# Mixing in a new order of stages, and the statistics of the scan's output made in the scan

## The edit

In the scan, VectorE makes four `bn_stats` and ScalarE one sum of absolute values for each output tile, and they are stored as 25 numbers for each token. The mixing loads these instead of making them from `delta_out`. The stages of the mixing stand in a new order with longer lags (up to 5 where it was 3), with deeper buffers. The factor of the gate is no longer made with a power on GpSimd: `1/sqrt(ss + eps*64*(1+e)^2)` is made by an exp with another bias, a square and an add on VectorE, a `Sqrt` on ScalarE and a reciprocal on VectorE. TensorE's list is cut into smaller stages.

```diff
 # scan, VectorE: after each output tile
+            def moments(g, q):
+                def f(n, j):
+                    if g == 0 and q == 0 and n >= TPS:
+                        dve.wait_ge(ds_out[j], (n - j) * 32)
+                    dve.wait_ge(o_taken[g], NQ * n + q + 1)
+                    for h in range(H):
+                        ins = v.bn_stats(ds[:, j, g, q, 0, 6 * h:6 * h + 6], o[:, j % 2, g, q, DV * h:DV * h + DV])
+                    ins.then_inc(o_summed, 1)
+                return f
...
-                           (0, invert(2 * q)), (0, mask(1, q)), (0, rest(1, q)), (0, state(0, q)), (0, outputs(0, q)),
-                           (0, invert(2 * q + 1))]
+                           (0, invert(2 * q)), (late, moments(0, (q - 1) % NQ)), (0, mask(1, q)), (0, rest(1, q)), (0, state(0, q)),
+                           (0, outputs(0, q)), (0, invert(2 * q + 1)), (late, moments(1, (q - 1) % NQ))]
 # scan, ScalarE
+                    s_.activation(junk[:, g, :], o[:, j % 2, g, q, :], ACT.Abs,
+                                  accum_out=ds[:, j, g, q, 0, 6 * H:6 * H + 1]).then_inc(o_abs, 1)
...
-                stages += [(late, state(1, (q - 1) % NQ)), (0, values(0, q)), (0, state(0, q)), (0, values(1, q))]
+                stages += [(late, state(1, (q - 1) % NQ)), (late, absolute(0, (q - 1) % NQ)), (0, values(0, q)),
+                           (0, state(0, q)), (late, absolute(1, (q - 1) % NQ)), (0, values(1, q))]
 # mixing: the lists of stages
 # GpSimd
-            pipeline(pool, B, [(1, value_features), (0, static_gate), (0, moments_in), (2, scale_heads), (1, moments_out)], 4)
+            pipeline(pool, B, [(2, value_features), (0, static_gate), (1, moments_in), (3, moments_out), (4, scale_heads)], 4)
 # VectorE
-            pipeline(dve, B, [(0, stats(0)), (2, features2), (0, stats(1)), (1, logits), (0, stats(2)), (0, stats(3)),
-                              (1, weights), (2, gate), (1, combine), (0, features), (1, combine_rest), (3, finish)], 4)
+            pipeline(dve, B, [(3, stats_out), (0, stats(SHORT)), (2, logits), (4, gate), (0, stats(VAL)), (1, features),
+                              (0, stats(LONG)), (2, weights), (4, gate_factor), (3, features2), (5, finish), (2, combine)], 4)
 # ScalarE
-            pipeline(act, B, [(3, take_of), (2, take_fo), (0, absolute(0)), (2, gelu2), (1, exp_logits), (2, exp_gate),
-                              (0, absolute(1)), (0, norms), (0, take_fe), (0, gelu), (1, absolute2), (1, norms2)], 4)
+            pipeline(act, B, [(2, gelu), (0, absolute(LONG)), (5, take_of), (4, gelu2), (4, exp_gate), (2, exp_logits),
+                              (1, norms), (3, absolute2), (4, gate_root), (3, norms2), (0, absolute(SHORT)), (1, take_fe),
+                              (0, absolute(VAL)), (3, take_fo)], 4)
 # TensorE
-            pipeline(pe, B, [(2, hidden2), (2, gate), (3, output), (0, hidden), (0, hidden_stats), (0, logit), (2, turn_of)], 4)
+            pipeline(pe, B, [(3, gate), (4, output), (0, turn_fe), (0, hidden), (2, turn_fo), (0, hidden_stats), (2, hidden2),
+                             (3, turn_of), (2, hidden2_stats), (0, logit)], 4)
 # mixing: the factor of the gate. GpSimd
-                ch.link(g.tensor_tensor(og[:, 1, :], og[:, 0, :], og[:, 0, :], ALU.mult))
-                ch.link(g.tensor_tensor(f1[:, :, :], ss[:, b % 2, :].rearrange("p (j h) -> p j h", j=TPS), bc(og[:, 1, :], H, 2), ALU.mult))
-                ch.link(g.tensor_tensor(f1[:, :, :], f1[:, :, :], bc(c["eps"][:, :], TPS, 1), ALU.add))
-                ch.link(g.tensor_tensor(f2[:, :, :], f1[:, :, :], bc(c["nhalf"][:, 0:H], TPS, 1), ALU.pow))
-                mark(pool, g.tensor_tensor(f2[:, :, :], f2[:, :, :], bc(og[:, 0, :], H, 2), ALU.mult), Z["f_done"], n)
 # VectorE
-                ch.link(v.tensor_scalar(ez[:, :], ez[:, :], 1.0, math.sqrt(DV), ALU.add, ALU.mult))
-                mark(dve, v.reciprocal(og[:, 0, :], ez[:, :]), Z["f_ready"], n)
+                ch.link(v.tensor_scalar(ez[:, :], ez[:, :], 1e17, math.sqrt(EPS * DV), ALU.min, ALU.add))
+                ch.link(v.tensor_tensor(ez[:, :], ez[:, :], ez[:, :], ALU.mult))
+                mark(dve, v.tensor_tensor(f1[:, :, :], ss[:, b, :].rearrange("p (j h) -> p j h", j=TPS), bc(ez[:, :], H, 2), ALU.add),
+                     Z["square_ready"], n)
...
+                mark(dve, v.reciprocal(f2[:, :, :], f3[:, :, :]), Z["f_ready"], n)
 # ScalarE
+                s.activation(f3[:, :, :], f1[:, :, :], ACT.Sqrt).then_inc(Z["root_ready"], 1)
```

More of the change, by code:

```diff
@@ L257, in constants @@
         for i, k in enumerate(STATS):
-            loads.append((wg1s[4 * i:4 * i + 4, :], a["Wg1"][D:D + 16, :].rearrange("(t k) n -> k t n", k=4)[k]))
+            of_k = a["Wg1"][D:D + 16, :].rearrange("(t k) n -> k t n", k=4)[k]
+            loads += [(wg1s[4 * i:4 * i + 2, :], of_k[0:2]), (wg1s[4 * i + 2:4 * i + 3, :], of_k[3:4]), (wg1s[4 * i + 3:4 * i + 4, :], of_k[2:3])]
             for t in range(2):
@@ L410, in _ @@
             link(v.reciprocal(static[:, :], small[:, 8:12]))
-            link(v.tensor_scalar(nbog2[:, :], bog2[:, :], -1.0, None, ALU.mult))
+            link(v.tensor_scalar(nbog2[:, :], bog2[:, :], -1.0, 0.5 * math.log(EPS * DV), ALU.mult, ALU.add))
             dve.wait_ge(scales_set, 1)
@@ L1209, in scan @@
         o = sb("o", [P, 2, 2, NQ, D])
-        X = c["wgu"][:, :, :].rearrange("p k n -> p (k n)")[:, 0:2 * CH * CH].rearrange("p (b i k) -> p b i k", b=2, i=CH)
-        XT, prod = sb("XT", [P, 2, CH, CH]), sb("prod", [P, CH * CH // 4])
+        spare = c["wgu"][:, :, :].rearrange("p k n -> p (k n)")
+        X = spare[:, 0:2 * CH * CH].rearrange("p (b i k) -> p b i k", b=2, i=CH)
+        junk = spare[:, 2 * CH * CH:2 * CH * CH + 2 * D].rearrange("p (g n) -> p g n", g=2)
+        ds = sb("ds", [P, TPS, 2, NQ, 1, 6 * H + 1])
+        ds_out = [sem(f"s_ds_out{j}") for j in range(TPS)]
+        o_summed, o_abs = sem("s_o_summed"), sem("s_o_abs")
+        XT, prod = sb("XT", [P, 2, CH, CH]), spare[:, 2 * CH * CH + 2 * D:2 * CH * CH + 3 * D]
         inverted, chain = sem("s_inverted"), sem("s_chain")
@@ L1279, in store, with store_moments @@
                         sp.dma_start(tokens["delta"][j][:, first + 4 * g + s], o[CH * s:CH * s + CH, b, g, :, :]).then_inc(o_out[b], 16)
-            unrolled(N, [(0, load_gram), (2, store_inverse), (0, load), (2, store)], ways=4)
+            def store_moments(n, j):
+                first = (n - j) * (ST // TPS)
+                sp.wait_ge(o_abs, 2 * NQ * (n + 1))
+                sp.wait_ge(o_summed, 2 * NQ * (n + 1))
+                hold(sp, fence_sp)
+                for g in range(2):
+                    for s in range(4):
+                        sp.dma_start(moments_d[j][:, first + 4 * g + s], ds[CH * s:CH * s + CH, j, g, :, :, :]).then_inc(ds_out[j], 16)
+            unrolled(N, [(0, load_gram), (2, store_inverse), (0, load), (2, store), (3, store_moments)], ways=4)
+            for j in range(TPS):
+                sp.wait_ge(ds_out[j], 128 * (N // TPS))
             for b in range(2):
@@ L1437, in values, with absolute, f @@
                 return f
+            def absolute(g, q):
+                def f(n, j):
+                    if g == 0 and q == 0 and (not isinstance(n, int) or n >= TPS):
+                        act.wait_ge(ds_out[j], (n - j) * 32)
+                    act.wait_ge(o_taken[g], NQ * n + q + 1)
+                    ready(act, o_abs, 2 * NQ * n + 2 * q + g - 1 if not isinstance(n, int) else max(0, 2 * NQ * n + 2 * q + g - 1))
+                    s_.activation(junk[:, g, :], o[:, j % 2, g, q, :], ACT.Abs,
+                                  accum_out=ds[:, j, g, q, 0, 6 * H:6 * H + 1]).then_inc(o_abs, 1)
+                return f
             act.wait_ge(zeroed, 3)
@@ L1552, in mix @@
     tok = {m: d[m].rearrange("(s j) p c -> s p j c", j=TPS) for m in ("delta", "acc", "br", "v")}
+    moments_d = d["moments"].rearrange("(s j) p t c -> s p j t c", j=TPS)
     xnT_d = d["xnT"].rearrange("k p (s t) -> s p k t", t=L)
     out_d = out.rearrange("s (j p) c -> s p j c", p=P)
-    SHORT, LONG, DELTA, VAL = range(4)
+    SHORT, LONG, VAL, DELTA = range(4)
+    WEIGHT = (0, 1, 3, 2)
+    BNS, ABS = (SHORT, VAL, LONG), (LONG, SHORT, VAL)
     es = ExitStack()
@@ L1597, in mix @@
         acc_in, out_out = ([sem(f"m_{m}{i}") for i in range(2)] for m in ("acc_in", "out_out"))
-        chains = {m: Chain(sem(f"m_{m}_chain")) for m in ("a", "c", "c2", "d", "e", "g", "h")}
+        chains = {m: Chain(sem(f"m_{m}_chain")) for m in ("a", "c", "c2", "d", "e", "h")}
         es.callback(zero_semaphores, nc, sems)
@@ L1604, in load, with load_x @@
             def load(n, b):
-                past(sp, Z["abs_ready"], n, 4, 16)
+                past(sp, Z["abs_ready"], n, 4, 12)
+                past(sp, Z["ss_ready"], n, 4)
                 past(sp, Z["mixed"], n, 4)
+                hold(sp, Z["fence_sp"])
```

(93 more changed lines are left out.)

71 lines of the change are left out of this document (42 added, 29 removed).

## What the kernel has to compute

```python
def head_stats(x):                       # x: tokens x 4 heads x 64
    mean = x.mean(-1)
    var = ((x - mean[..., None]) ** 2).mean(-1)
    am = jnp.abs(x).mean(-1)
    l2 = jnp.sqrt((x * x).sum(-1))
    return jnp.stack([mean, var, am, l2], -1).mean(2)
...
delta_out = ...                          # delta rule, a scan over chunks of 32 tokens
stats = jnp.concatenate([head_stats(t) for t in (local_short, local_long, delta_out, v_direct)], -1)
gate_in = jnp.concatenate([hidden_states, stats], -1)
logits = (gelu(gate_in @ Wg1 + bg1) @ Wg2 + bg2) / softplus(logit_temp)
p = softmax(logits); p = clip(p, 0.02, None); p = p / p.sum(-1, keepdims=True)
o = p0 * local_short + p1 * local_long + p2 * delta_out + p3 * v_direct
o = o + (sigmoid(conv_res_logit) * sigmoid(hidden_states @ Wres + bres)) * local_short
og_in = jnp.concatenate([hidden_states, head_stats(o), head_stats(v_direct)], -1)
og = sigmoid(gelu(og_in @ Wog1 + bog1) @ Wog2 + bog2)
o = rmsnorm(o * og, norm_w)              # x * rsqrt(mean(x * x) + EPS) * w, per head
return x + o.reshape(B, L, -1) @ Wo + ffn(xn)
```

## Where the time went without the edit

| | before |
|---|---|
| median of 3 runs | 3879.93 us (3867.57 to 3881.72) |
| profiled execution | 3880.96 us, span 3879.5 us |
| TensorE busy | 3349.1 us, 86% of the span |
| VectorE busy | 2920.2 us, 75% |
| ScalarE busy | 1988.1 us, 51% |
| GpSimd busy | 1596.3 us, 41% |
| mean granted TensorE clock | 0.918 |

### Profiler output for the unedited kernel

How to read it: one execution, slowest core, us unless ns; L and a number is a source line. 1 busy time by engine, 2 the same in 40 slices (tenths; PEclk the granted TensorE clock), 3 DMA queues, 4 the chain that set the end, 5 groups by cost and what they waited for, 6 DMA issues and landing times. The chain is left out here.

```text
span 3879.5 us, 78511 instructions
## 1 busy us (share of the span) xinstructions
PE 3349.1 (86%) x23650; PEld 2370.9 (61%) x23650; DVE 2920.2 (75%) x7965; ACT 1988.1 (51%) x4395; POOL 1596.3 (41%) x2142
## 2 busy tenths in 40 slices
PE   1799999999999799999939895999999688888887
PEld 0466666666666454444439894888887355555554
DVE  3688888888888578878839963877444788888885
ACT  1354545454545388888814341221222677777774
POOL 0345454545454466666600003222221344554443
PEclk9999999999999999999969997998999778888787
DMA  9211111111111256666679996666764544444431
GB/s 216 62 59 55 58 55 58 55 58 55 58 56 58 59 160 178 177 177 178 174 180 277 292 268 153 159 164 150 166 158 111 175 149 134 144 151 149 152 127 44
DMA packets 743685, 515.03 MB, mean 133 GB/s; under 512 B 364168, under 2 KB 695072, under 8 KB 740384
## 3 DMA queue, kind: packets, MB, share of 16 engines
q1 hardware_dynamic: 729104, 481.19, 45.6%
q0 software_dynamic: 9600, 29.37, 2.2%
q10 hardware_dynamic: 4752, 1.50, 0.2%
HBM read 307.29 MB, written 221.38 MB: 136 GB/s over the span
## 5 line engine op out<-in xcount | busy, mean ns | idle before, releaser
L634 PE MATMUL banks<-wgu,f_xT 128*128 128x352 f32 x2048 | 642.2, 467 | 27.2 <-ACT f_xT L578 23.6
L634 PEld LDWEIGHTS banks<-wgu,f_xT 128*128 128x128 f32 x2048 | 380.0, 190 | 251.7 <-issue 59.3
L946 PE MATMUL banks<-p_xT,wqkv 128*128 128x512 f32 x768 | 374.1, 610 | 41.1 <-DVE p_y L798 28.2
L652 PE MATMUL banks<-wd,f_hT 128*128 128x256 f32 (+1 forms) x1536 | 377.5, 387 | 2.6 <-ACT f_hT L602 2.6
L1169 PE MATMUL banks<-l_win,l_band 128*64 128x64 f32 x4096 | 301.8, 335 | 70.4 <-DMA l_band<-bands_d 48.4
L1169 PEld LDWEIGHTS banks<-l_win,l_band 128*64 128x64 f32 x4096 | 299.2, 169 | 73.0 <-issue 70.7
L652 PEld LDWEIGHTS banks<-wd,f_hT 128*128 128x128 f32 (+1 forms) x1536 | 280.7, 189 | 98.7 <-issue 42.5
L796 DVE SCALAR_TENSOR_TENSOR p_y<-banks,taps,p_y 128x511 f32<-128x511 f32 x320 | 238.9, 747 | 93.8 <-ACT p_y L870 88.2
L607 ACT COPY f_dn<-banks 128x256 f32<-128x256 f32 x128 | 47.8, 373 | 510.7 <-PE banks L652 510.7
L1704 DVE BATCH_NORM_STATS2 m_bn<-m_X 128x6 f32<-128x64 f32 x2048 | 268.2, 210 | 21.6 <-DMA m_X<-loc_d 16.0
L1149 ACT COPY l_loc<-banks 128x512 f32<-128x512 f32 x128 | 133.0, 1039 | 253.7 <-PE banks L1169 253.7
(11 more groups left out here) (235 smaller groups left out, 7900.7 us busy)
## 6 DMA issues: line engine op xcount, KB each, us to landing
loc_d<-l_loc SPq DMA_DIRECT2D x16, 2048.0 KB, 13.6
s_qk<-qkT_d SPq DMA_DIRECT2D x64, 512.0 KB, 6.4
m_X<-loc_d SPq DMA_DIRECT2D x64, 512.0 KB, 6.7
bands_d<-taps_d SPq DMA_DIRECT2D x4, 4096.0 KB, 38.6
f_x<-in_hidden_states SPq DMA_DIRECT2D x128, 128.0 KB, 2.1
xnT_d<-f_xT SPq DMA_DIRECT2D x128, 128.0 KB, 1.9
f_keep<-in_hidden_states SPq DMA_DIRECT2D x128, 128.0 KB, 2.0
acc_d<-f_dn POOLq DMA_DIRECT2D x128, 128.0 KB, 2.1
```

Of the source, the lines that this page charges most:

```text
L634: ins = t.matmul(psum[2 + 2 * m + half][:, 0:GH], xT[:, b, 2 + k, :], c["wgu"][:, k, at:at + GH], start=k == 0, stop=k == 1)
L652: ins = t.matmul(psum[1][:, 0:D], hT[0:w, b, k, :], c["wd"][0:w, k, :], start=k == 0, stop=k == 5)
L946: ins = t.matmul(banks[:, p % 2, :], c["wqkv"][:, k, i // 2, (i % 2) * P:(i % 2 + 1) * P], xT[:, b, k, :], start=k == 0, stop=k == 1)
```

## Forecast, written ahead of the run

VectorE was taken to bound the mixing after the change: 3880 us less 95 for the mixing plus 25 for scan, store and loads gave 3810, set at 3795 us as first and last steps are not full; range 3715 to 3865.

## Measured

The kernel now needs 3.4% less time.

The kernel after the change takes 3743.82 us (median of 4 runs, 3738.11 to 3757.99), the kernel before on the same chip 3877.49 us. The ratio is 0.9664 (95% interval 0.9629 to 0.9699): 134 us or 3.4% faster. The profiled execution has a span of 3736.5 us, 143 us less than that of before.

The account below looks back on a forecast made before the run.

Parts of the forecast that it names:

- a step of 21.5 us: Mixing after the change: VectorE is the longest engine and, with short waits in its chains, a step takes 21.5 us.
- 18.9 us a step: Mixing: VectorE's busy time for one sequence falls from 21.9 us to about 18.9 us.
- a ring of all the engines: Mixing before: no engine is full; 3 to 4 us of a 25.4 us step are hand-over waits among all engines.
- 3.4 us off VectorE: Mixing: VectorE loses 16 of its 64 statistics per sequence, 3.4 us at 210 ns each.
- The 0.4 us put down for the gate: Mixing: VectorE gets about 0.4 us more work per sequence for the gate.
- the part of the scan's new work that shows: Scan: VectorE gets 0.84 us in each of 128 half-steps; about 20 us shows in the first half, the second hides it.
- The 5 us for the last store and the loads: Scan's last store and loads of small rows: they add about 5 us.
- 37 full steps: Mixing: longer lags cost two steps more than 35; 37 x 21.5 = 795 us, about 95 us less.
- the slower case: TensorE's clock stays at 0.80 or falls, a step stays at 25 us: about 3925 us; chance of slower 0.08.
- Three table loads of 1.28 us in place of five: Mixing, ScalarE: grouping gelu, exp and sqrt leaves three table loads of 1.28 us per sequence instead of five.
- GpSimd's power was not the limit: Mixing: the power leaves GpSimd, which is not the limit; no time was put on it.
- about 17 us a step at full clock: Mixing: TensorE keeps its work, 21.3 us at a clock of 0.80, which at full clock would be about 17 us.

## Afterwards

### Why the prediction was right, and where its sizes were off

The main cause. Before, a step of the mixing was in the main held by a ring of TensorE and ScalarE: the gate's matmuls waited for a gelu that stood in ScalarE's list behind eight sums and behind the copy of TensorE's own transposes, and these stood behind the output that follows the gate. The new order, with longer lags and more buffers, takes the gelu out of that place: TensorE's wait for it fell from 37.0 us to 3.5 us in 400 us of the mixing. Then VectorE's own work sets the step (before the change the chain of what held the kernel up lies 10% on VectorE in these 400 us, after it 84%, with no other engine in it), and only then is it worth something that 16 statistics of each sequence were moved to the scan. Each half alone shows it: the statistics in the scan alone took 3895.67 us, ratio 1.0007, nothing; the new order alone gave 1.6% (ratio 0.984); both give 3.4%. Of the 89 us by which the mixing is shorter with both than with the new order alone (722 for 811 us), the statistics are about 64 us (32 times 2.0) and 25 us are gaps at the end of VectorE's loop, whose cause is open. What the order, the lags and the buffers each give was not separated. TensorE's waits from 3200 to 3600 us (in all, times, longest), before, for the gate's gelu, the gelu of the hidden layer and the copy of the transposed features:

```profile
PE banks L1937 <- ACT m_g L1869: 37.0, 15, 3.1
PE banks L1931 <- ACT m_g L1859: 12.5, 16, 0.8
PE banks L1911 <- ACT m_feT L1853: 11.9, 16, 0.7
```

and after the change, for VectorE's features and the gate's gelu:

```profile
PE banks L1971 <- DVE m_fe L1766: 32.3, 16, 5.1
PE banks L2008 <- ACT m_g L1932: 3.5, 5, 1.0
```

61 us of waits for ScalarE became 3.5 us; what TensorE now waits for is VectorE's features.

The prediction had VectorE as the longest engine after the change, with a step of 21.5 us: right in kind. With 16 statistics put back on VectorE the regular step went from 20.5 to 22.5 us, and with a few small operations taken from it (the power put back on GpSimd) to 19.8 us. The size was 20.6 us on average, and that it came so near is in part luck. VectorE's work was put at 18.9 us a step and is 19.7 us (364.6 us from 3200 to 3600 us, in which 18.5 times 74 matmuls pass), while 2.6 us of waits were allowed and less than 1 us is left in a regular step: two errors with opposite signs.

The prediction read 3 to 4 us of each old step as waits in a ring of all the engines: the amount was read rightly, the ring was not. It ran mainly through TensorE and ScalarE. Leaving out four of ScalarE's sums in it shortened the step by 1.3 us (ratio 0.9906); taking as many out of the later half of ScalarE's list, with 16 of VectorE's statistics, shortened nothing. Had VectorE's statistics stood in it, moving them to the scan would have paid by itself. VectorE stood on a second path that was nearly as long: the chain took it in three of about 16 steps.

The prediction took 3.4 us off VectorE, 16 statistics at 210 ns: mis-sized. 210 ns is the length of one statistic, and they overlap: 2048 of them kept VectorE busy for 268.2 us, 131 ns each, so 16 are 2.1 us (2.0 us fewer were measured). Other work moved by less: the multiply-adds that mix the paths became shorter (585 to 510 ns, 0.9 us in a step) and the product before them longer (432 to 556 ns, 0.5 us). The 0.4 us put down for the gate was right: four small operations, 0.8 us in all, stand where there were two, 0.4 us in all.

The prediction charged about 20 us for the part of the scan's new work that shows: this term failed. In the scan four statistics took 0.60 us, not 0.84 (512 in 76.8 us), and a half-step (one of 128) stayed at 4.24 us in the second half. In the first half, where the cost was expected, the mean half-step is 4.93 us where it was 4.96. The whole scan took 613.2 us before and 603.8 us after, but with the old scan again and the new order it took 629.8 us: the difference is within what the same scan varies by. The 5 us for the last store and the loads were 9 us in the hand-over, which the earlier end of the scan hid in the traced run.

The prediction counted 37 full steps where there had been 35. The first and last steps are far from full (17.6 and 15.2 us), more so than it allowed. The mixing was forecast to gain 95 us and gained 142 us: 37 steps were set at 795 us and took 722, and the 35 old ones, set at 890 us, took 864.5. The scan was to cost 25 us and no cost shows. Hence 3743.82 us in place of 3795 us. The sum for the slower case does not come out as written: 3880 + 35 + 25 is 3940 us, and 3925 us only if 15 us go off for the first and last steps, as in the main sum.

Three table loads of 1.28 us in place of five were right, and one of those that went, before the gate's gelu, stood in the old ring; what that alone gave was not separated from the order. That GpSimd's power was not the limit was right too. The power's replacement was a loss: with the power back on GpSimd the kernel took 3726.04 us (ratio 0.9577 for 0.9664), in the main since the square, the add and the last reciprocal stand on the engine that now sets the step.

The prediction gave TensorE about 17 us a step at full clock: the clock rose only from 0.80 to 0.86, and TensorE is busy for 19.6 us a step (363.5 us in the same 18.5 steps), nearly as long as VectorE. What the clock is worth by itself was not isolated: with half of the output matmuls left out it fell, to 0.71 in the old order and 0.79 in the new one, and gave all or most of the cut work back.

### What to carry to other kernels

Where three engines are each busy for 77 to 86% of a step, as VectorE, TensorE and ScalarE were here before the change, follow the chain through one whole step and write down which engines are in it, before pricing work on any of them: work taken from an engine outside the ring became a wait here (67.6 us for 29.1 in 400 us). An in-order list can make a ring out of two stages that have nothing to do with each other; here a new order with longer lags and more buffers opened it. When the ring is open, move even small operations off the engine that then sets the step, also to a slower one that has room.

### What the runs showed of the hardware that was not expected

TensorE's granted clock took back what was cut. With 8 of 74 matmuls of each sequence left out, its mean fell from 0.80 to 0.71 (old order) and from 0.86 to 0.79 (new order), and the remaining matmuls became longer: with the cut, in the old order, the 256-column ones took 634 ns for 532. "TensorE: Matmul & The Clock Gate" in the Trainium skill, part 1, says that the slow clock is the default and that activity releases it; the runs agree in direction. After the change the narrow matmuls stand together: TensorE's list ends with the logits (4 columns) and begins with the gate (1 column). TensorE alone in one step after the change (busy, clock, DMA share, GB/s): wide matmuls and transposes, the logits, the gate, the output.

```profile
3406.00:3409.80 3.80, 3.80 (x15) 1.00 0.00 0
3409.80:3411.75 1.95, 1.95 (x17) 0.91 0.49 53
3411.75:3413.50 1.75, 1.75 (x9) 0.50 0.74 173
3413.50:3419.60 6.10, 6.05 (x17) 0.61 1.09 357
```

It falls from 2.4 GHz (1.00) to 1.2 GHz (0.50) towards the end of the logits, stays there in the gate, and the output's wide matmuls, next in the list, run mostly at 1.2 GHz (0.61) before it is back. That the narrow matmuls cause the fall was not tested.

At the end of its loop's body VectorE idled for 16.1 us in 5 passes after the change, 41.6 us with the new order alone and 3.5 us before, at the first stage of the next pass. With the power put back on GpSimd it was 14.9 us, and in the changed kernel with half the output matmuls left out 6.8 us. In "Runtime: NRT & Kernel Launch", instruction fetch mechanics, the Trainium skill says that a sequencer fetches its next page by its own DMA queue and that this is mostly hidden, but that a taken branch out of the pages at hand has to wait for its target's page; the gaps, at a backward branch, would fit the second, if that is what they are. The packets of an instruction queue (q14) do not settle it: 96 before and 130 after, but 129 with gaps of 6.8 us and 105 with 14.9. The four longest gaps from 3200 to 3600 us after the change fall together with loads of data, at 292 to 309 GB/s where the mean there is 173 to 181; that is only seen, not tested, and the cause stays open.
